# State-space loop of a two-layer vision model: the scan's state in one SBUF buffer of 463 columns per item

## The chip, the cores and the metric

The kernel runs on one core of one Trainium2 chip. A core has five engines with queues of their own: TensorE (PE) multiplies matrices, VectorE (DVE), ScalarE (ACT) and GpSimd (POOL) work elementwise, and SyncE (SP) issues DMAs. Engines are ordered against each other by semaphores. Data lies in SBUF or, for the results of PE among others, in PSUM, both with 128 partitions. The metric is device time in microseconds.

## The reference

Two layers, each a state-space block (a Mamba block) over images and a mixture of experts over their tokens. The change touches the recurrence of the state-space block alone, which is, for each image:

```python
def step(h, inputs):
    dt_t, B_t, C_t, u_t = inputs
    dA = jnp.exp(dt_t[:, :, None] * A)
    h = dA * h + (dt_t * u_t)[:, :, None] * B_t[:, None, :]
    y = jnp.einsum('bdn,bn->bd', h, C_t)
    return (h, y)
```

There are 4 images (sequences) of 2305 steps, 128 inner channels and 16 states per channel. All data is fp32.

## The kernel before

`phase_mamba(nc, a, g, l)` is the state-space block of layer `l`. A sequence is cut into five chunks (`CPB`) of 462 steps (`TC`), so a layer has 20 chunks (`NCH`). The 128 x 16 pairs of channel and state are spread over 16 items (`ITEMS`) of 128 partitions each: an item is a group of 32 channels and four states. Per chunk `k` and item `i` there are these steps, all on tiles of 128 x 462:

- ACT computes the decay exp(dt A) into one of five PSUM banks `state` (line 663, its loop from line 652).
- POOL computes `dbu` = (dt u) B from two rows of `rep` in SBUF, into a ring of four rows (line 740). It stays at most four items ahead of the scan.
- DVE runs the scan h = decay h + dbu over the 462 columns with one instruction. For the eleven items of `ON_DVE` the scan writes back into its PSUM bank and starts from a column of `carry` (line 858). For the five items of `ON_POOL` (1, 4, 7, 10, 13) it writes into `last` in SBUF, and starts from that buffer's own last column (line 855).
- The product with C, the readout: for the eleven items DVE multiplies the bank with rows of `rep` into `hc` in SBUF (line 844), two neighbouring items with one instruction of 924 columns where both are DVE's (five times a chunk), item 0 alone with 462. Ahead of it, a copy saves the bank's last column into `carry` for the next chunk (line 841). For the five others POOL multiplies `last` with a row of `rep` into `hcp` (line 735), three items behind its own `dbu`.
- PE sums the sixteen products over the states into `ysum` by matmuls with a selection matrix (lines 535 and 540).

`rep` holds, for two chunks by turns, the rows of dt, dt u, B and C replicated over the partitions; SP loads them by DMA one chunk ahead (`replicate_dt`, `replicate_bc`). Beside the items, ACT, PE and POOL prepare the inputs of chunk k + 2 (`prep_...`; POOL's part is one product, line 698), and DVE gates the chunk before (`gate`, line 821). The order of each engine's instructions is the order of the program; DVE's readout of a pair comes one item after the pair's second scan. At the start of each of the four sequences DVE zeroes the carries (lines 828 and 830).

In the setup of the first layer, `vector_weights` (line 213) multiplies two SBUF tiles of 128 x 128, twice for each layer's weights. In the second layer the buffers `hc`, `last`, `hcp` and `dbu` also hold rows of tokens ahead of the loop.

Of the kernel before, what the change touches and what calls it, by code (L numbers as in the profile page):

```python
# [60 lines left out]
def bank_user(k, i):  # L61
    n = k * ITEMS + i - 1
    while state_bank(*divmod(n, ITEMS)) != state_bank(k, i):
        n -= 1
    return divmod(n, ITEMS)


def hc_slot(k, n):
    i = ON_DVE[n]
    return (COPIES[-1] * k + GROUP[i]) % PAIR_SLOTS * 2 + SECOND[i]  # L70


def slot_user(k, n):
    g = k * ND + n - 1
    while hc_slot(*divmod(g, ND)) != hc_slot(k, n):
        g -= 1
    return g


# [185 lines left out]
def phase_mamba(nc, a, g, l):  # L265
# [4 lines left out]
    with ExitStack() as ctx:  # L270
# [30 lines left out]
        decay_ready, dbu_ready, scan_done, carry_done = sem("decay_ready"), sem("dbu_ready"), sem("scan_done"), sem("carry_done")  # L301
# [21 lines left out]
        if l == 0:  # L323
            tiles = x_tiles(nc, a, g, ctx, room, state[:, 2:5, :], ysum)
        else:
            flat = [x[0:TT, :, :].rearrange("p n c -> p (n c)") for x in (hc, last, hcp, dbu)]
            more = [flat[i][:, j * GT * C:(j + 1) * GT * C].rearrange("p (n c) -> p n c", n=GT)
                    for i, j in ((0, 0), (0, 1), (0, 2), (1, 0), (1, 1), (1, 2), (2, 0), (3, 0))]
            tiles = expert_tiles(nc, a, g, ctx, 0, room[0:TT, 0:NT * C].rearrange("p (n c) -> p n c", n=NT), more)
# [14 lines left out]
        def _(sp):  # L344
# [104 lines left out]
            if l == 0:  # L449
                sp.wait_ge(rows_zeroed, 1)  # L450
                zeros = hc[:, :, :].rearrange("p n c -> p (n c)")
# [5 lines left out]
        def _(pe):  # L457
# [66 lines left out]
            for k in range(NCH):  # L524
# [44 lines left out]
        def _(act):  # L569
# [118 lines left out]
        def _(pool):  # L688
# [34 lines left out]
            for pair in range(NCH // 2):  # L723
                for par in range(2):
# [33 lines left out]
        def _(dve):  # L758
            for s in (scan_done, carry_done, hc_ready, front_dve, added):
                dve.sem_inc(s, START)  # L760
# [65 lines left out]
            for b in range(B):  # L826
                dve.wait_ge(carry_done, START + COPIES[-1] * CPB * b)
# [1034 lines left out]
```

## Time and profile before

| | us |
|---|---|
| median of 3 runs | 1864.92 |
| lowest and highest run | 1864.27, 1867.18 |
| span of the profiled execution | 1861.4 |
| state-space loop of layer 0, first scan to last product | 481.87 |
| state-space loop of layer 1 | 483.75 |
| one chunk in the middle of a loop, first scan to first scan | 23.92 |

The profile shows one execution, from its first to its last instruction. Busy time is the time in which an engine worked on at least one instruction; a group's mean is the mean duration of one instruction. Instructions of one engine can overlap at their ends, so durations add up to more than the time from start to start.

### The profile page before, as it was taken

The numbers are of one execution on the slowest core, as the hardware profiler recorded it, in microseconds if no ns is written. First come the engines' busy times: TensorE is split into PE (matmuls) and PEld (weight loads), VectorE is DVE, ScalarE is ACT, GpSimd is POOL, SyncE is SP. The second block draws the span as 40 slices with busy tenths as digits, with TensorE's granted clock in tenths as the row PEclk, the third lists the DMA queues.
The fourth block names the chain that finished last, engine by engine and source line by source line (L and its number), as shares of the span: only waits on it lengthen the run. The fifth ranks groups of instructions, "written<-read, shape, count | busy, mean of one in ns | idle before, by whom it ended". The sixth has DMA issues, their size and how long they took to land. (4 is left out here: it accounts for less than half of the span.)

```text
span 1861.4 us, 22687 instructions
## 1 busy us (share of the span) xinstructions
PE 1570.8 (84%) x6468; PEld 980.9 (53%) x6469; DVE 1218.4 (65%) x2004; ACT 986.6 (53%) x1616; POOL 1158.1 (62%) x1136
## 2 busy tenths in 40 slices
PE   5788888888878999999982589888888868599996
PEld 3333333333348998888981234333333328466664
DVE  5899999999996621111115499999999997411112
ACT  4888888888641212222223788888888751112212
POOL 2699999999971002444445399999999982222310
PEclk8899999999998999999995699999999998599997
DMA  4898988888815116777755889888888834324313
GB/s 112 193 209 194 196 192 191 191 187 192 184 40 179 37 51 200 225 221 215 230 158 131 182 194 194 192 194 187 192 191 187 186 82 140 102 71 125 126 64 111
DMA packets 103395, 300.13 MB, mean 161 GB/s; under 512 B 18700, under 2 KB 74140, under 8 KB 92700
## 3 DMA queue, kind: packets, MB, share of 16 engines
q1 hardware_dynamic: 90760, 280.47, 62.1%
q0 software_dynamic: 12544, 18.63, 4.3%
q8 instruction: 35, 0.57, 0.1%
q14 instruction: 56, 0.46, 0.1%
HBM read 248.41 MB, written 49.19 MB: 160 GB/s over the span
## 5 line engine op out<-in xcount | busy, mean ns | idle before, releaser
L740 POOL TENSOR_TENSOR mamba_dbu<-mamba_rep 128x462 f32<-128x462 f32 x640 | 680.5, 1088 | 51.4 <-DMA mamba_rep<-bc_rows 25.2
L858 DVE TENSOR_TENSOR_SCAN mamba_state<-mamba_state,mamba_carry,mamba_dbu 128x462 f32<-128x462 f32 x440 | 500.4, 1169 | 17.6 <-POOL mamba_dbu L740 11.4
L540 PE MATMUL mamba_ysum<-mamba_hc,all_sel 128*128 128x462 f32 x880 | 399.3, 566 | 107.9 <-DVE mamba_hc L844 107.9
L663 ACT ACTIVATE mamba_state<-mamba_rep,all_m_acol 128x462 f32<-128x462 f32 x640 | 391.2, 639 | 177.7 <-DVE mamba_hc L844 122.9
L540 PEld LDWEIGHTS mamba_ysum<-mamba_hc,all_sel 128*128 128x128 f32 x880 | 161.1, 191 | 316.5 <-DVE mamba_hc L844 184.8
L844 DVE TENSOR_TENSOR mamba_hc<-mamba_state,mamba_rep 128x924 f32<-128x924 f32 (+1 forms) x240 | 247.0, 1029 | 0.0
L855 DVE TENSOR_TENSOR_SCAN mamba_last<-mamba_state,mamba_last,mamba_dbu 128x462 f32<-128x462 f32 x200 | 230.3, 1152 | 0.0
L1488 DVE TENSOR_TENSOR moe_h<-moe_sg,moe_up 128x512 f32<-128x512 f32 x62 | 42.6, 687 | 284.6 <-PE moe_up L1297 277.9
L735 POOL TENSOR_TENSOR mamba_hcp<-mamba_last,mamba_rep 128x462 f32<-128x462 f32 x200 | 214.5, 1073 | 4.8 <-DVE mamba_last L855 3.9
L535 PE MATMUL mamba_ysum<-mamba_hcp,all_sel 128*128 128x462 f32 x400 | 189.3, 555 | 0.0
L1258 POOL DMA_INDIRECT token_rows<-moe_eo,moe_row x44 | 69.8, 1586 | 134.8 <-ACT moe_eo L1431 123.9
L1242 POOL DMA_INDIRECT moe_xs<-normed_rows,moe_row x44 | 43.5, 989 | 151.3 <-DVEq L1579 83.1
L1737 POOL DMA_INDIRECT last_rows<-experts_eo,all_row x32 | 31.5, 985 | 153.0 <-DVE experts_eo L1712 153.0
L1688 ACT ACTIVATE experts_hT<-experts_hid,weights_b 128x432 f32<-128x432 f32 x64 | 39.7, 620 | 156.3 <-PE experts_hid L1662 156.3
L535 PEld LDWEIGHTS mamba_ysum<-mamba_hcp,all_sel 128*128 128x128 f32 x400 | 76.1, 191 | 81.5 <-issue 73.2
L1339 PE MATMUL moe_down<-weights_wd,moe_h 128*128 (+1 forms) x496 | 117.4, 380 | 0.9 <-ACT moe_eo L1431 0.9
L1671 PE MATMUL experts_down<-weights_w,experts_hT 128*108 128x256 f32 x512 | 112.5, 380 | 1.2 <-ACT experts_hT L1688 0.7
L1671 PEld LDWEIGHTS experts_down<-weights_w,experts_hT 128*108 128x108 f32 x512 | 87.9, 173 | 24.5 <-ACT experts_hT L1688 1.9
L1662 PE MATMUL experts_hid<-experts_xT,weights_w 128*128 128x432 f32 x256 | 97.0, 539 | 0.7 <-issue 0.7
L1339 PEld LDWEIGHTS moe_down<-weights_wd,moe_h 128*128 128x128 f32 x496 | 89.5, 190 | 10.9 <-issue 1.3
L663 ACT ACT_TABLE_LOAD x72 | 92.4, 1283 | 1.3
L1431 ACT ACTIVATE moe_eo<-moe_down,moe_weight 128x256 f32<-128x256 f32 x44 | 20.8, 473 | 136.0 <-PE moe_down L1339 136.0
(243 smaller groups left out, 2334.6 us busy)
## 6 DMA issues: line engine op xcount, KB each, us to landing
mamba_rep<-bc_rows SPq DMA_DIRECT2D x160, 462.0 KB, 14.0
mamba_rep<-dt_rows SPq DMA_DIRECT2D x160, 462.0 KB, 7.7
weights_wgu<-in_L_gu_dram SPq DMA_DIRECT2D x88, 512.0 KB, 4.4
dt_rows<-mamba_dd SPq DMA_DIRECT2D x160, 115.5 KB, 2.3
weights_w<-in_L_w_dram SPq DMA_DIRECT2D x16, 1024.0 KB, 8.2
mamba_xs<-seq_scratch SPq DMA_DIRECT2D x68, 116.0 KB, 9.7
normed_rows<-xn SPq DMA_DIRECT2D x16, 288.0 KB, 6.3
weights_wd<-in_L_wd_dram SPq DMA_DIRECT2D x8, 512.0 KB, 9.1
```

The source lines that it names most:

```text
L535: nc.tensor.matmul(ysum[:, 0:TC], sel[:, i % NG, :], hcp[:, (NP_ * k + n) % HCP, :], start=False, stop=end).then_inc(hcp_summed, 1)
L540: nc.tensor.matmul(ysum[:, 0:TC], sel[:, i % NG, :], hc[:, hc_slot(k, n), :], start=False, stop=end).then_inc(hc_summed, 1)
L663: nc.scalar.activation(state[:, state_bank(k, i), 0:TC], rep[:, par * REP_ROWS + i % NG, :], ACT.Exp, scale=m["acol"][:, i:i + 1]).then_in ...
L735: pool.tensor_tensor(hcp[:, (NP_ * k + n) % HCP, :], last[:, n, :], rep[:, first + 3 * NG + i // NG, :], ALU.mult).then_inc(hcp_ready, 1)
L740: pool.tensor_tensor(dbu[:, i % 4, :], rep[:, first + NG + i % NG, :], rep[:, first + 2 * NG + i // NG, :], ALU.mult).then_inc(dbu_ready, 1)
L844: nc.vector.tensor_tensor(hc[:, slot:slot + width, :], state[:, bank:bank + width, 0:TC], c_rep.broadcast_to([P, width, TC]), ALU.mult).th ...
L855: nc.vector.tensor_tensor_scan(last[:, n, :], bank, dbu[:, i % 4, :], last[:, n, TC - 1:TC], ALU.mult, ALU.add).then_inc(scan_done, 1)
L858: nc.vector.tensor_tensor_scan(bank, bank, dbu[:, i % 4, :], carry[:, i:i + 1], ALU.mult, ALU.add).then_inc(scan_done, 1)
L1258: pool.indirect_dma_start(out=g["to"][r % 2][:, :], out_offset=bass.IndirectOffsetOnAxis(ap=row[:, r:r + 1], axis=0), in_=eo[:, r % 2, :], ...
L1339: mm = nc.tensor.matmul(down[:, 0:C], h[:, par, f * P:(f + 1) * P], weights, start=(f == 0), stop=(f == FC0 - 1), skip_group_check=True)
L1662: mm = nc.tensor.matmul(hid[:, f % 2, 0:CAP], w1[:, par, k, f * P:(f + 1) * P], xT[:, par, k, :], start=(k == 0), stop=(k == 1))
L1671: mm = nc.tensor.matmul(down[0:CT, i % 2, 0:C], hT[:, f, i * CT:(i + 1) * CT], w2[:, par, f, :], start=(f == 0), stop=(f == FC1 - 1))
```

## The change

The buffers `hc`, `hcp`, `last` and `carry` go. In their place stands `slots`, with 463 columns for each of the sixteen items. The scan of every item reads its decay from PSUM and writes columns 1 to 462 of its slot (`now`); it starts from column 462, which the chunk before left there. The product with C reads columns 1 to 462 and writes columns 0 to 461 (`past`), in place, so that column 462 keeps the state for the next chunk. PE reads `past`. The copies into `carry` go. The PSUM banks are used as a plain ring of five, free again after the scan of five items back. A scan now waits until PE has summed the same item of the chunk before, and the rings' own waits go. The diff, cut where names and unused helpers go:

```diff
-COPIES = tuple(sum(n in ON_DVE and not SECOND[n] for n in range(i + 1)) for i in range(ITEMS))
-GROUP = tuple(COPIES[i] - 1 for i in range(ITEMS))
-PAIR_SLOTS = 3
...
-HCP, HCD = 5, 2 * PAIR_SLOTS
-
-def state_bank(k, i):
-    return 4 if i in ON_POOL else (COPIES[-1] * k + GROUP[i]) % 2 * 2 + SECOND[i]
...
-        dbu, hc = sb("dbu", [P, 4, TC]), sb("hc", [P, HCD, TC])
-        hcp, last = sb("hcp", [P, HCP, TC]), sb("last", [P, NP_, TC])
-        carry = sb("carry", [P, ITEMS])
+        dbu, slots = sb("dbu", [P, 4, TC]), sb("slots", [P, ITEMS, TC + 1])
+        now, past = slots[:, :, 1:TC + 1], slots[:, :, 0:TC]
...
-            flat = [x[0:TT, :, :].rearrange("p n c -> p (n c)") for x in (hc, last, hcp, dbu)]
...
+            flat = slots[0:TT, :, :].rearrange("p n c -> p (n c)")
...
-                        nc.tensor.matmul(ysum[:, 0:TC], sel[:, i % NG, :], hcp[:, (NP_ * k + n) % HCP, :],
+                        nc.tensor.matmul(ysum[:, 0:TC], sel[:, i % NG, :], past[:, i, :],
                                          start=False, stop=end).then_inc(hcp_summed, 1)
...
-                        nc.tensor.matmul(ysum[:, 0:TC], sel[:, i % NG, :], hc[:, hc_slot(k, n), :],
+                        nc.tensor.matmul(ysum[:, 0:TC], sel[:, i % NG, :], past[:, i, :],
                                          start=False, stop=end).then_inc(hc_summed, 1)
...
-                        chunk, free = bank_user(k, i)
-                        if free in ON_POOL:
-                            act.wait_ge(scan_done, START + ITEMS * chunk + free + 1)
-                        else:
-                            act.wait_ge(hc_ready, START + ND * chunk + ON_DVE.index(LAST_OF[free]) + 1)
-                        nc.scalar.activation(state[:, state_bank(k, i), 0:TC], rep[:, par * REP_ROWS + i % NG, :], ACT.Exp,
+                        act.wait_ge(scan_done, START + ITEMS * k + i + 1 - BANKS)
+                        nc.scalar.activation(state[:, (ITEMS * k + i) % BANKS, 0:TC], rep[:, par * REP_ROWS + i % NG, :], ACT.Exp,
                                              scale=m["acol"][:, i:i + 1]).then_inc(decay_ready, 1)
...
                         pool.wait_ge(scan_done, START + ITEMS * k + i + 1)
-                        pool.wait_ge(hcp_summed, START + NP_ * k + n + 1 - HCP)
-                        pool.tensor_tensor(hcp[:, (NP_ * k + n) % HCP, :], last[:, n, :], rep[:, first + 3 * NG + i // NG, :],
+                        pool.tensor_tensor(past[:, i, :], now[:, i, :], rep[:, first + 3 * NG + i // NG, :],
                                            ALU.mult).then_inc(hcp_ready, 1)
...
-                pool.memset(hc[:, :, :], 0.0).then_inc(rows_zeroed, 1)
+                pool.memset(slots[:, 0, :], 0.0).then_inc(rows_zeroed, 1)
...
-                dve.wait_ge(carry_done, START + COPIES[-1] * CPB * b)
-                nc.vector.memset(carry[:, :], 0.0).then_inc(carry_zeroed, 1)
+                dve.wait_ge(hc_ready, START + ND * CPB * b)
                 dve.wait_ge(hcp_ready, START + NP_ * CPB * b)
-                nc.vector.memset(last[:, :, TC - 1], 0.0).then_inc(carry_zeroed, 1)
+                nc.vector.memset(slots[:, :, TC], 0.0).then_inc(carry_zeroed, 1)
...
                         dve.wait_ge(scan_done, START + ITEMS * k + end)
-                        nc.vector.tensor_copy(carry[:, i:end], state[:, bank:bank + width, TC - 1]).then_inc(carry_done, 1)
-                        dve.wait_ge(hc_summed, START + max(slot_user(k, m) for m in range(n, n + width)) + 1)
                         c_rep = rep[:, c_rows + i // NG:c_rows + (end - 1) // NG + 1, :]
-                        nc.vector.tensor_tensor(hc[:, slot:slot + width, :], state[:, bank:bank + width, 0:TC],
+                        nc.vector.tensor_tensor(past[:, i:end, :], now[:, i:end, :],
                                                 c_rep.broadcast_to([P, width, TC]), ALU.mult).then_inc(hc_ready, width)
...
                         if i in ON_POOL:
-                            n = ON_POOL.index(i)
-                            dve.wait_ge(hcp_ready, START + NP_ * k + n + 1 - NP_)
-                            nc.vector.tensor_tensor_scan(last[:, n, :], bank, dbu[:, i % 4, :],
-                                                         last[:, n, TC - 1:TC], ALU.mult, ALU.add).then_inc(scan_done, 1)
+                            dve.wait_ge(hcp_summed, START + NP_ * (k - 1) + ON_POOL.index(i) + 1)
                         else:
-                            nc.vector.tensor_tensor_scan(bank, bank, dbu[:, i % 4, :],
-                                                         carry[:, i:i + 1], ALU.mult, ALU.add).then_inc(scan_done, 1)
+                            dve.wait_ge(hc_summed, START + ND * (k - 1) + ON_DVE.index(i) + 1)
+                        nc.vector.tensor_tensor_scan(now[:, i, :], state[:, (ITEMS * k + i) % BANKS, 0:TC], dbu[:, i % 4, :],
+                                                     slots[:, i, TC:TC + 1], ALU.mult, ALU.add).then_inc(scan_done, 1)
```

## Rows read from the trace of the kernel before

**Rows 1.** The page's head and part 1: busy us of each engine.

```profile
span 1861.4 us, 22687 instructions
...
PE 1570.8 (84%) x6468; PEld 980.9 (53%) x6469; DVE 1218.4 (65%) x2004; ACT 986.6 (53%) x1616; POOL 1158.1 (62%) x1136
```

**Rows 2.** Busy time by stage: both state-space loops, then one chunk of the first.

```profile
core 0: us, PE busy (x) PEld busy (x) DVE busy (x) ACT busy (x) POOL busy (x), PEclk, DMA share, GB/s
66.61:548.48 481.87, 410.66 (x996) 179.99 (x994) 478.40 (x586) 381.54 (x577) 455.33 (x435) 0.99 0.84 181
1052.61:1536.36 483.75, 412.26 (x1000) 181.14 (x998) 478.50 (x586) 380.76 (x576) 455.98 (x437) 0.99 0.84 180
...
380.77:404.69 23.92, 21.07 (x54) 9.37 (x53) 23.89 (x31) 19.49 (x30) 22.85 (x23) 1.00 0.89 192
```

**Rows 3.** Groups by line and shape, four chunks, 332.92 to 428.78 us: busy, mean ns.

```profile
L740 POOL TENSOR_TENSOR mamba_dbu<-mamba_rep 128x462 f32<-128x462 f32 x65 | 69.4, 1087 | 3.8 <-DMA mamba_rep<-bc_rows 2.0 <-DVE mamba_state L858 0.2
L858 DVE TENSOR_TENSOR_SCAN mamba_state<-mamba_state,mamba_carry,mamba_dbu 128x462 f32<-128x462 f32 x44 | 50.0, 1169 | 0.0
...
L844 DVE TENSOR_TENSOR mamba_hc<-mamba_state,mamba_rep 128x924 f32<-128x924 f32 x21 | 23.3, 1110 | 0.0
L855 DVE TENSOR_TENSOR_SCAN mamba_last<-mamba_state,mamba_last,mamba_dbu 128x462 f32<-128x462 f32 x20 | 23.0, 1152 | 0.0
L735 POOL TENSOR_TENSOR mamba_hcp<-mamba_last,mamba_rep 128x462 f32<-128x462 f32 x20 | 21.4, 1069 | 0.1
...
L698 POOL TENSOR_TENSOR mamba_dd<-mamba_dd,mamba_u 128x462 f32<-128x462 f32 x4 | 4.3, 1080 | 0.0
```

**Rows 4.** Timeline of DVE, 340.5 to 345.5 us: start, duration, instruction, count.

```profile
340.53 2.25 DVE L858 TENSOR_TENSOR_SCAN mamba_state<-mamba_state,mamba_carry,mamba_dbu 128x462 f32<-128x462 f32 x2
342.69 1.16 DVE L855 TENSOR_TENSOR_SCAN mamba_last<-mamba_state,mamba_last,mamba_dbu 128x462 f32<-128x462 f32 x1
343.76 0.13 DVE L841 COPY mamba_carry<-mamba_state 128x2 f32<-128x2 f32 x1
343.81 1.11 DVE L844 TENSOR_TENSOR mamba_hc<-mamba_state,mamba_rep 128x924 f32<-128x924 f32 x1
344.84 1.18 DVE L858 TENSOR_TENSOR_SCAN mamba_state<-mamba_state,mamba_carry,mamba_dbu 128x462 f32<-128x462 f32 x1
```

**Rows 5.** Timeline of POOL, the same stretch.

```profile
339.68 1.17 POOL L735 TENSOR_TENSOR mamba_hcp<-mamba_last,mamba_rep 128x462 f32<-128x462 f32 x1
340.80 3.25 POOL L740 TENSOR_TENSOR mamba_dbu<-mamba_rep 128x462 f32<-128x462 f32 x3
344.00 1.01 POOL L735 TENSOR_TENSOR mamba_hcp<-mamba_last,mamba_rep 128x462 f32<-128x462 f32 x1
344.96 1.01 POOL L740 TENSOR_TENSOR mamba_dbu<-mamba_rep 128x462 f32<-128x462 f32 x1
```

**Rows 6.** Timeline of DVE in the setup, 18.4 to 19.1 us, POOL idle.

```profile
18.63 0.48 DVE L213 TENSOR_TENSOR all_m_wu<-mamba_rep 128x128 f32<-128x128 f32 x2
```

**Rows 7.** Timeline of DVE and POOL late in the setup, 62.1 to 65.3 us.

```profile
62.12 1.00 POOL L698 TENSOR_TENSOR mamba_dd<-mamba_dd,mamba_u 128x462 f32<-128x462 f32 x1 [3.35 <-DMA mamba_rep<-dt_rows]
...
62.15 1.12 DVE L213 TENSOR_TENSOR all_m_wu<-mamba_rep 128x128 f32<-128x128 f32 x1
...
63.08 1.21 POOL L740 TENSOR_TENSOR mamba_dbu<-mamba_rep 128x462 f32<-128x462 f32 x1
...
63.08 2.22 POOL L740 TENSOR_TENSOR mamba_dbu<-mamba_rep 128x462 f32<-128x462 f32 x2
63.19 1.25 DVE L213 TENSOR_TENSOR all_m_wu<-mamba_rep 128x128 f32<-128x128 f32 x1
```

**Rows 8.** Groups of DVE by line and shape, whole span: products of 462 columns.

```profile
L844 DVE TENSOR_TENSOR mamba_hc<-mamba_state,mamba_rep 128x462 f32<-128x462 f32 x40 | 25.1, 628 | 0.0
...
L771 DVE TENSOR_TENSOR mamba_ab<-mamba_ab,mamba_rr 128x462 f32<-128x462 f32 x4 | 2.6, 641 | 1.9 <-ACT mamba_ab L602 1.8
```

**Rows 9.** Timeline of POOL at the start of a chunk, 354.3 us.

```profile
354.35 1.16 POOL L740 TENSOR_TENSOR mamba_dbu<-mamba_rep 128x462 f32<-128x462 f32 x1 [0.81 <-DMA mamba_rep<-bc_rows]
```

More of the change, by code:

```diff
@@ L48 @@
 SECOND = tuple(i in ON_DVE and i - 1 in ON_DVE for i in range(ITEMS))
-COPIES = tuple(sum(n in ON_DVE and not SECOND[n] for n in range(i + 1)) for i in range(ITEMS))
-GROUP = tuple(COPIES[i] - 1 for i in range(ITEMS))
-PAIR_SLOTS = 3
 LAST_OF = tuple(i + 1 if FIRST[i] else i for i in range(ITEMS))
 SUM_ORDER = tuple(sorted(range(ITEMS), key=lambda i: LAST_OF[i] + 2 if i in ON_DVE else i + 3.1))
-HCP, HCD = 5, 2 * PAIR_SLOTS
-def state_bank(k, i):
-    return 4 if i in ON_POOL else (COPIES[-1] * k + GROUP[i]) % 2 * 2 + SECOND[i]
[L61 to L77, printed above, removed]
 AT_SILU, AT_EXP, AT_ONE, AT_BC, AT_LN, AT_U, AT_DTU, AT_Y, AT_ADD, AT_DD = 1, 4, 5, 6, 9, 9, 15, 2, 5, 13
@@ L300, in phase_mamba @@
         front_mm, front_act, front_pool, front_dve = sem("front_mm"), sem("front_act"), sem("front_pool"), sem("front_dve")
-        decay_ready, dbu_ready, scan_done, carry_done = sem("decay_ready"), sem("dbu_ready"), sem("scan_done"), sem("carry_done")
+        decay_ready, dbu_ready, scan_done = sem("decay_ready"), sem("dbu_ready"), sem("scan_done")
         hc_ready, hc_summed, carry_zeroed = sem("hc_ready"), sem("hc_summed"), sem("carry_zeroed")
@@ L325, in phase_mamba @@
         else:
-            flat = [x[0:TT, :, :].rearrange("p n c -> p (n c)") for x in (hc, last, hcp, dbu)]
-            more = [flat[i][:, j * GT * C:(j + 1) * GT * C].rearrange("p (n c) -> p n c", n=GT)
-                    for i, j in ((0, 0), (0, 1), (0, 2), (1, 0), (1, 1), (1, 2), (2, 0), (3, 0))]
+            flat = slots[0:TT, :, :].rearrange("p n c -> p (n c)")
+            more = [flat[:, j * GT * C:(j + 1) * GT * C].rearrange("p (n c) -> p n c", n=GT) for j in range(NT // GT)]
             tiles = expert_tiles(nc, a, g, ctx, 0, room[0:TT, 0:NT * C].rearrange("p (n c) -> p n c", n=NT), more)
@@ L450, in _ @@
                 sp.wait_ge(rows_zeroed, 1)
-                zeros = hc[:, :, :].rearrange("p n c -> p (n c)")
+                zeros = slots[:, 0, :]
                 for dst in (g["xs"], *g["to"]):
@@ L758, in _ @@
         def _(dve):
-            for s in (scan_done, carry_done, hc_ready, front_dve, added):
+            for s in (scan_done, hc_ready, front_dve, added):
                 dve.sem_inc(s, START)
@@ L826, in _ @@
             for b in range(B):
-                dve.wait_ge(carry_done, START + COPIES[-1] * CPB * b)
-                nc.vector.memset(carry[:, :], 0.0).then_inc(carry_zeroed, 1)
+                dve.wait_ge(hc_ready, START + ND * CPB * b)
                 dve.wait_ge(hcp_ready, START + NP_ * CPB * b)
-                nc.vector.memset(last[:, :, TC - 1], 0.0).then_inc(carry_zeroed, 1)
+                nc.vector.memset(slots[:, :, TC], 0.0).then_inc(carry_zeroed, 1)
                 for c in range(CPB):
                     k = b * CPB + c
-                    dve.wait_ge(carry_zeroed, b * 2 + 2)
+                    dve.wait_ge(carry_zeroed, b + 1)
                     dve.wait_ge(rep_loaded, 16 * NS * (k + 1))
@@ L838, in read_out @@
                         end = LAST_OF[i] + 1
-                        n, width, bank, slot = ON_DVE.index(i), end - i, state_bank(k, i), hc_slot(k, ON_DVE.index(i))
+                        width = end - i
                         dve.wait_ge(scan_done, START + ITEMS * k + end)
-                        nc.vector.tensor_copy(carry[:, i:end], state[:, bank:bank + width, TC - 1]).then_inc(carry_done, 1)
-                        dve.wait_ge(hc_summed, START + max(slot_user(k, m) for m in range(n, n + width)) + 1)
                         c_rep = rep[:, c_rows + i // NG:c_rows + (end - 1) // NG + 1, :]
-                        nc.vector.tensor_tensor(hc[:, slot:slot + width, :], state[:, bank:bank + width, 0:TC],
+                        nc.vector.tensor_tensor(past[:, i:end, :], now[:, i:end, :],
                                                 c_rep.broadcast_to([P, width, TC]), ALU.mult).then_inc(hc_ready, width)
@@ L850, in _ @@
                         dve.wait_ge(dbu_ready, done + 1)
-                        bank = state[:, state_bank(k, i), 0:TC]
                         if i in ON_POOL:
-                            n = ON_POOL.index(i)
-                            dve.wait_ge(hcp_ready, START + NP_ * k + n + 1 - NP_)
-                            nc.vector.tensor_tensor_scan(last[:, n, :], bank, dbu[:, i % 4, :],
-                                                         last[:, n, TC - 1:TC], ALU.mult, ALU.add).then_inc(scan_done, 1)
-                        else:
-                            nc.vector.tensor_tensor_scan(bank, bank, dbu[:, i % 4, :],
-                                                         carry[:, i:i + 1], ALU.mult, ALU.add).then_inc(scan_done, 1)
+                            dve.wait_ge(hcp_summed, START + NP_ * (k - 1) + ON_POOL.index(i) + 1)
+                        else:
+                            dve.wait_ge(hc_summed, START + ND * (k - 1) + ON_DVE.index(i) + 1)
+                        nc.vector.tensor_tensor_scan(now[:, i, :], state[:, (ITEMS * k + i) % BANKS, 0:TC], dbu[:, i % 4, :],
+                                                     slots[:, i, TC:TC + 1], ALU.mult, ALU.add).then_inc(scan_done, 1)
                         if i == AT_Y:
```

## Prediction, made before the changed kernel ran

> **What bounds the kernel now.** I read the busy shares first, then the loop as a whole and one of its chunks, then the order of instructions on the two fullest engines, and last the one place of this trace where those two meet in the way that the change brings.
>
> The page's first part [rows 1] names PE (84%), but that is a mean over stages. The view of stages [rows 2] isolates the two state-space loops, 481.87 and 483.75 us long, 965.6 of the span's 1861.4: DVE is busy 99% of each, POOL 94%, PE 85%, ACT 79%. In a single chunk (20 to a loop) DVE is busy 23.89 of 23.92 us and POOL 22.85. So a chunk lasts as long as DVE's list of instructions, and POOL is within 1.1 us of being the bound itself. DMA (0.89 of the chunk) shows only as a short wait of POOL at a chunk's start [rows 9], and DVE hardly ever waits for it.
>
> What DVE's list is made of stands in [rows 3] and in order in [rows 4]: two scans of a pair (340.53), one scan of a POOL item (342.69), the carry copy, the product with C on 924 columns, the next scan at 344.84. From start to start that is 1.08, 1.08, 1.07, 0.05 and 1.03 us: 4.31 for three items. The copy costs 0.05 and not its 0.13, since it overlaps its neighbours. POOL's list for three items is three products dbu and one readout [rows 5]: 340.80 to 344.00 for the three, 0.96 for the readout. An operation of POOL takes about 1.01 or 1.17 us, and the next starts some 0.05 before its end. Per chunk: 16 x 1.087 + 5 x 1.069 + 1.080 = 23.8 us of durations [rows 3], less 22 x 0.05 of overlap = **22.7 us** when POOL never waits.
>
> **The change, part by part.**
>
> *Copies gone.* Six copies a chunk at 0.05 us = 0.3 us of DVE's path [rows 4].
>
> *Scan writes SBUF, not PSUM.* Eleven scans a chunk go over to what the five POOL items do already: 1.152 instead of 1.169 us [rows 3], 0.017 x 11 = 0.2 us saved.
>
> *Product reads SBUF, not PSUM.* By itself: a product from PSUM and SBUF takes 628 ns on 462 columns, one with both inputs in SBUF 641 [rows 8]. Six instructions x 0.013 = 0.1 us lost. So DVE's own list would fall from 23.92 to about 23.5 us. That is what the change shows at first sight, and it is not what I forecast.
>
> *What the product's new place does to POOL.* Before, each DVE instruction of the loop had one input in PSUM. After, the product reads the state row and the C row from SBUF, while POOL reads two SBUF rows nearly all the time. The trace has this meeting in the setup, at line 213, a DVE product of 128 columns with both inputs in SBUF. With POOL idle two of them take 0.48 us together [rows 6]. Beside a busy POOL they take 1.12 and 1.25 [rows 7], and the ends tell why: POOL's operation ends at 63.12, the first product at 63.27; POOL's next ends at 64.29, the second product at 64.44. Each waits until the running POOL operation is through and finishes 0.15 us behind it. POOL pays too: its operation at 63.08 ends 1.17 after its predecessor, against 1.12 from end to end for the slower kind of POOL operation (339.68 to 340.80 [rows 5]); so 0.05 us for a product whose 128 columns last 0.13 us at the product's slope (0.48 us per 462 columns, from 1.110 - 0.628 [rows 3, 8]). DVE got its turn at both boundaries although POOL had its next operation queued.
>
> The Trainium skill states this as a rule: in "SBUF — State Buffer", section "Who interferes with whom", a DVE instruction with two SBUF inputs contends with a GpSimd instruction that reads SBUF, and the one that comes second blocks until the first is through. The rows agree that the second one blocks, but show less than whole instructions added up: by the rule's letter the sum would be rival 2's, by the rows it is the following.
>
> So DVE and POOL take turns for the product. A 924-column product pushes POOL by 0.05 + (924 - 128) columns at 0.48/462 = 0.05 + 0.83 = 0.87 us, the single one of item 0 (462 columns) by 0.05 + 0.35 = 0.39. Bounds, since no row shows a long product beside POOL: from below 0.83 (handover wholly hidden), from above its full duration and the 0.15, 1.26 us (0.78 for the single). I take 0.87, as the only rows of a handover give it. A gain I exclude: two readers that take turns cannot beat two that don't meet.
>
> *POOL's readout in place.* Two of five readouts take 1.17 and three 1.01 (mean 1.069 [rows 3]; both kinds in [rows 5]), the same items in each chunk, so it goes with the operands' place. The new rows lie elsewhere: all fast would be -0.3 us a chunk, all slow +0.5. I take +0.15.
>
> *New waits.* A scan now waits until PE has summed its item one chunk earlier, on DVE's queue in front of all later scans and products. What it waits for lies a whole chunk, some 24 us, back in PE's queue, so it costs nothing; PE has 2.9 us idle in a chunk [rows 2] as cover. If that were gone it would be PE's delay. The wait before the memset at each of four sequences now is for a product that has just begun instead of its copy: under 1.1 us x 8 in the whole kernel. ACT's exponentials wait for a scan five items back instead of a product, which is earlier. SP's queue and its order don't change.
>
> *Sum.* Three items now cost POOL about 4.2 us and DVE 4.26 without copies and waits. With turns: a product must wait for the POOL operation under way, and POOL's next waits for the product. Take a product that ends at 0. DVE runs three scans, 3.24 us, and POOL three operations, about 3.15. The product then asks just after POOL began its fourth, waits for it until 4.2, and pushes the fifth by 0.87. Period 4 x 1.04 + 0.87 = about 5.0 instead of 4.31, with POOL never idle: **POOL becomes the bound**, by the turns it must give and not by its own work. Per chunk: 22.7 + 5 x 0.87 + 0.39 + 0.15 = **27.6 us**. Loading a chunk's rows, nearly late today [rows 9], gets 3.7 us more and stays hidden; so do the 8.8 us by which the two loops exceed 40 x 23.92, stalls at the layers' starts. Both loops: 40 x 27.6 = 1104, against 965.6 [rows 2]: **+138 us**. Nothing outside the loops changes by more than a microsecond or two (the memset of the zero rows is smaller). The span goes from 1861.4 [rows 1] to 2000; the median of the runs, 1864.9, is 3.5 above the profiled span, so 2003.
>
> With the bounds: low 22.4 + 5 x 0.83 + 0.35 = 26.9 us a chunk, +110, 1975; high 23.2 + 5 x 1.26 + 0.78 = 30.3, +245, 2110.
>
> **The rivals.**
>
> 1. *Faster: no taking of turns in the loop.* If a product of DVE reads both rows without meeting POOL, only 23.5 us of DVE's list is left, POOL's 22.7 stays hidden, and 40 x -0.4 = -16 us: 1849. For it: other DVE instructions on SBUF and PSUM run beside POOL for the whole loop at steady durations. Against it: line 213, whose two waits end with POOL's operations to within 0.01 us of each other [rows 7]. It decides at any push below 0.2 us a product, since POOL's slack today is 1.2 us in six products.
>
> 2. *Slower still: whole instructions added up.* If neither side's start-up is hidden, a chunk is POOL's 23.8 of durations and the products' 5 x 1.11 + 0.63 = 6.2: 30.0 us, 1200 for both loops, +234, 2099. For it: POOL's operations have a fixed part that may have to be run again after a wait. Against it: the 0.05 us in [rows 7].
>
> 3. *Only DVE waits.* POOL's push of 0.05 may be all there is, if POOL goes on between DVE's columns. Then DVE bounds: 23.5 plus six waits of half an operation, 0.52 each, = 26.6; 1065, +99, 1964. For it: that push is small. Against it: a product that could share would not have waited for the end.
>
> 4. *The change does less than it says.* The copies are gone for certain; effects that cancel to within 0.2% are left as a remainder.
>
> **How the numbers follow.** Forecast (2003, own range 1975 to 2060) 0.68; rival 1 0.07; rival 2 0.13; rival 3 0.10; remainder 0.02. A difference under 0.2% (about 4 us) can't be told from no change here. Faster 0.07, same 0.02, slower 0.91. The range takes in the forecast with its bounds and rival 2, 0.81 together, which reaches from 1975 to 2100; I set its lower end at 1970.
>
> **What would show it.** A chunk of the loop (first scan to first scan) of about 27.6 us. DVE's product on 924 columns near 1.9 us instead of 1.11 (it starts, waits about 0.8, ends about 1.0 behind a POOL operation), its scans unchanged at 1.15. One POOL operation in four stretched by about 0.9, POOL busy over 95% of a chunk, its waits for C rows gone. If products stay at 1.11, rival 1 is right; if they stretch and POOL's operations don't, rival 3; a chunk of 30 with gaps at each handover is rival 2. The forecast is wrong if POOL keeps two or more operations ahead of a waiting product (then DVE's waits grow and the time goes beyond the range), or if PE, less busy, is granted a slower clock than the 0.99 of the loops [rows 2] and becomes the bound.

## The result, and the profile after

| | before | after |
|---|---|---|
| median, us (4 runs each) | 1865.86 | 2005.04 |
| lowest and highest, us | 1864.27, 1867.18 | 2004.17, 2005.88 |
| ratio to before, 95% interval | | 1.0741 [1.0726, 1.0756] |
| span of the profiled execution, us | 1861.4 | 2002.4 |
| both state-space loops, us | 965.6 | 1106.7 |

The changed kernel is 7.4% slower. The forecast was 2003 us, in a range of 1970 to 2100.

Page of the changed kernel, head and part 1; it answers to [rows 1]:

```profile
span 2002.4 us, 22243 instructions
...
PE 1608.1 (80%) x6468; PEld 993.5 (50%) x6469; DVE 1353.0 (68%) x1756; ACT 988.2 (49%) x1616; POOL 1338.6 (67%) x1136
```

Its busy time by stage: both loops, then one chunk, 425.62 to 453.14 us (columns: stage, us, busy time and count of PE, PEld, DVE, ACT, POOL; granted clock; DMA share; GB/s). It answers to [rows 2]:

```profile
core 0: us, PE busy (x) PEld busy (x) DVE busy (x) ACT busy (x) POOL busy (x), PEclk, DMA share, GB/s
64.03:616.92 552.89, 431.62 (x999) 186.93 (x997) 547.49 (x463) 382.43 (x577) 547.07 (x436) 0.96 0.73 158
1123.96:1677.78 553.82, 434.53 (x1000) 188.43 (x998) 547.03 (x463) 381.43 (x576) 547.93 (x437) 0.95 0.73 157
...
425.62:453.14 27.52, 21.48 (x53) 9.31 (x52) 27.42 (x24) 21.25 (x33) 27.52 (x23) 1.00 0.78 167
```

The loops are 141.1 us longer, and the span is 141.0 longer: outside the loops nothing changed. A chunk takes 27.52 us here, and POOL is busy in all of it. DVE is at 27.42, but not all of that is work: its products count their waits as busy. ACT is busy for as long as before (763.9 us in both loops, against 762.3) and PE for 43 us more (866.1 against 822.9); neither is near the loops' 1106.7 us.

Its groups in four chunks, 370.42 to 481.14 us (shapes, count, busy us, mean ns), against [rows 3]:

```profile
L703 POOL TENSOR_TENSOR mamba_dbu<-mamba_rep 128x462 f32<-128x462 f32 x65 | 72.9, 1147 | 0.0
L815 DVE TENSOR_TENSOR_SCAN mamba_slots<-mamba_state,mamba_slots,mamba_dbu 128x462 f32<-128x462 f32 x64 | 71.2, 1156 | 0.0
...
L698 POOL TENSOR_TENSOR mamba_slots<-mamba_slots,mamba_rep 128x462 f32<-128x462 f32 x20 | 36.9, 1847 | 0.0
L804 DVE TENSOR_TENSOR mamba_slots<-mamba_slots,mamba_rep 128x924 f32<-128x924 f32 x21 | 36.6, 1744 | 0.5
```

The scans are unchanged (1.156 us). DVE's product on 924 columns went from 1.110 to 1.744 us on the mean, POOL's readout from 1.069 to 1.847, its dbu from 1.087 to 1.147. In both loops DVE's idle time grew only from 8.7 to 12.2 us and POOL's fell from 54.3 to 11.7: the loss lies inside the instructions.

The timeline of one group shows how, DVE first, then POOL (start, us, instruction); it answers to [rows 4, 5] and has the pattern of [rows 7]:

```profile
414.84 1.88 DVE L804 TENSOR_TENSOR mamba_slots<-mamba_slots,mamba_rep 128x924 f32<-128x924 f32 x1
416.65 3.31 DVE L815 TENSOR_TENSOR_SCAN mamba_slots<-mamba_state,mamba_slots,mamba_dbu 128x462 f32<-128x462 f32 x3
419.88 1.89 DVE L804 TENSOR_TENSOR mamba_slots<-mamba_slots,mamba_rep 128x924 f32<-128x924 f32 x1
421.69 1.17 DVE L815 TENSOR_TENSOR_SCAN mamba_slots<-mamba_state,mamba_slots,mamba_dbu 128x462 f32<-128x462 f32 x1
```

```profile
417.55 2.12 POOL L703 TENSOR_TENSOR mamba_dbu<-mamba_rep 128x462 f32<-128x462 f32 x2
419.63 1.16 POOL L663 TENSOR_TENSOR mamba_dd<-mamba_dd,mamba_u 128x462 f32<-128x462 f32 x1
420.75 1.89 POOL L698 TENSOR_TENSOR mamba_slots<-mamba_slots,mamba_rep 128x462 f32<-128x462 f32 x1
```

DVE hands out its product at 419.88. POOL began an operation at 419.63 and ends it at 420.79; the product ends at 421.77, 0.98 us behind it. POOL's next operation starts at 420.75 and takes 1.89 us where an undisturbed one of its kind takes 1.00: 0.88 us more. From product to product DVE needs 419.88 - 414.84 = 5.04 us, against 4.31 before.

### The profile page after: what moved, and what is told of

Same layout as the page of the kernel before. It is cut to its first block and busy times, and to the rows that moved or that the text cites. A ratio compares the mean times of both kernels' runs of the same rounds, so it can differ in the third digit from the quotient of the medians.

```text
span 2002.4 us, 22243 instructions
## 1 busy us (share of the span) xinstructions
PE 1608.1 (80%) x6468; PEld 993.5 (50%) x6469; DVE 1353.0 (68%) x1756; ACT 988.2 (49%) x1616; POOL 1338.6 (67%) x1136
## 5 line engine op out<-in xcount | busy, mean ns | idle before, releaser
L815 DVE TENSOR_TENSOR_SCAN mamba_slots<-mamba_state,mamba_slots,mamba_dbu 128x462 f32<-128x462 f32 x640 | 712.4, 1157 | 19.9 <-POOL mamba_dbu L703 12.7
L703 POOL TENSOR_TENSOR mamba_dbu<-mamba_rep 128x462 f32<-128x462 f32 x640 | 707.6, 1132 | 15.8 <-issue 10.6
L509 PE MATMUL mamba_ysum<-mamba_slots,all_sel 128*128 128x462 f32 x880 | 415.1, 585 | 171.1 <-DVE mamba_slots L804 171.0
L804 DVE TENSOR_TENSOR mamba_slots<-mamba_slots,mamba_rep 128x924 f32<-128x924 f32 (+1 forms) x240 | 397.2, 1655 | 4.5 <-DVE mamba_slots L815 0.5
L698 POOL TENSOR_TENSOR mamba_slots<-mamba_slots,mamba_rep 128x462 f32<-128x462 f32 x200 | 368.6, 1843 | 1.5 <-DVE mamba_slots L815 1.5
L509 PEld LDWEIGHTS mamba_ysum<-mamba_slots,all_sel 128*128 128x128 f32 x880 | 161.6, 195 | 388.9 <-DVE mamba_slots L804 272.0
L504 PE MATMUL mamba_ysum<-mamba_slots,all_sel 128*128 128x462 f32 x400 | 192.1, 562 | 0.0
L504 PEld LDWEIGHTS mamba_ysum<-mamba_slots,all_sel 128*128 128x128 f32 x400 | 78.3, 196 | 83.0 <-issue 79.1
L498 PE MATMUL mamba_ysum<-mamba_u,all_m_diag 128*128 128x462 f32 x80 | 43.7, 630 | 67.2 <-DVE mamba_y L784 67.2
L1254 PE MATMUL moe_gate<-moe_xrT,weights_wgu 128*128 128x128 f32 x704 | 85.9, 275 | 3.1 <-DMA weights_wgu<-in_L_gu_dram 3.1
```

Of the source, the lines that this page charges most:

```text
L504: nc.tensor.matmul(ysum[:, 0:TC], sel[:, i % NG, :], past[:, i, :], start=False, stop=end).then_inc(hcp_summed, 1)
L509: nc.tensor.matmul(ysum[:, 0:TC], sel[:, i % NG, :], past[:, i, :], start=False, stop=end).then_inc(hc_summed, 1)
L698: pool.tensor_tensor(past[:, i, :], now[:, i, :], rep[:, first + 3 * NG + i // NG, :], ALU.mult).then_inc(hcp_ready, 1)
L703: pool.tensor_tensor(dbu[:, i % 4, :], rep[:, first + NG + i % NG, :], rep[:, first + 2 * NG + i // NG, :], ALU.mult).then_inc(dbu_ready, 1)
L804: nc.vector.tensor_tensor(past[:, i:end, :], now[:, i:end, :], c_rep.broadcast_to([P, width, TC]), ALU.mult).then_inc(hc_ready, width)
L815: nc.vector.tensor_tensor_scan(now[:, i, :], state[:, (ITEMS * k + i) % BANKS, 0:TC], dbu[:, i % 4, :], slots[:, i, TC:TC + 1], ALU.mult, ...
```

## The experiments

Two theories about those 141 us stand against each other. **Turns**: a DVE product with two SBUF inputs and a POOL operation run one after the other. **Form**: the odd row length, the product's shift in place or the scans' new waits are slow. A third question is the price: what one meeting costs, and whether it is always the same.

### One input of the product moved back to PSUM

```diff
-                        nc.vector.tensor_tensor(past[:, i:end, :], now[:, i:end, :],
-                                                c_rep.broadcast_to([P, width, TC]), ALU.mult).then_inc(hc_ready, width)
+                        bank = state_bank(k, i)
+                        nc.vector.tensor_tensor(past[:, i:end, :], now[:, i:end, :],
+                                                state[:, bank:bank + width, 0:TC], ALU.mult).then_inc(hc_ready, width)
```

The banks are handed out by `state_bank`, and ACT waits for them, as in the kernel before.

> The changed kernel with one operand moved: DVE's product reads its state row from the SBUF slot as before, but its second factor from the item's PSUM bank (which still holds the decay) instead of the C row in SBUF. So the output is not the model's (states times decay instead of C). For this the PSUM banks are given out and freed as in the kernel before the change. Buffer of 463 columns, product in place, no copies, the scans' new waits: all kept. Theory of turns (a DVE product with two SBUF inputs and a POOL operation run one after the other): no meeting is left, DVE's own list bounds again, a chunk takes 23.5 us, the product on 924 columns 1.11 us, POOL's operations 1.0 to 1.17, total about 1849. Rival (the odd row length, the shift in place or the new waits cost the time): a chunk stays near 27.6 us and the total near 2005.

Measured: 1858.64 us, 0.9957 of before [0.9944, 0.997]. Both loops of this run by stage, and its product on 924 columns:

```profile
64.71:543.92 479.21, 413.48 (x1000) 181.85 (x998) 470.31 (x463) 380.40 (x576) 454.64 (x437) 0.99 0.84 182
1049.48:1529.81 480.33, 412.98 (x1000) 181.26 (x998) 470.41 (x463) 380.92 (x576) 454.58 (x437) 0.99 0.84 181
```

```profile
L823 DVE TENSOR_TENSOR mamba_slots<-mamba_slots,mamba_state 128x924 f32<-128x924 f32 x200 | 218.8, 1094 | 4.5 <-DVE mamba_slots L834 0.5
```

The whole loss is gone, and the buffer of 463 columns, the shift in place and the waits are all still there: so the form does not cost the time, the second SBUF input does. DVE's busy time in the loops is 940.7 us against 956.9, so its list fell by 0.4 us a chunk as worked out for rival 1. The total fell by less than the 16 us that this makes: the loops are 959.5 us long, 6.1 shorter. DVE waits more, as the run with ACT's copies below shows for the same chunk length.

### Two of five pairs meet POOL, then one

On the kernel of the experiment above:

```diff
+                        c_rep = rep[:, c_rows + i // NG:c_rows + (end - 1) // NG + 1, :].broadcast_to([P, width, TC])
...
-                                                state[:, bank:bank + width, 0:TC], ALU.mult).then_inc(hc_ready, width)
+                                                c_rep if i in (5, 11) else state[:, bank:bank + width, 0:TC],
+                                                ALU.mult).then_inc(hc_ready, width)
```

> As the run before in this list, but two of a chunk's five pair products (items 5 and 6, 11 and 12) read the C rows from SBUF again; the other three and the single one read their PSUM bank (their output is not the model's). Theory of turns with a price per product: POOL 22.7 + 2 x 0.87 = 24.4 us a chunk, DVE 23.5 plus two waits of up to 1 us, so 24.5 to 25.5, in total 1887 to 1927. The two products near 1.9 us, the three others 1.11. Rival (two meetings fit into the slack that POOL has, or any meeting at all brings the whole loss): 1850 or 2005.

Measured: 1921.6 us, 1.0285 [1.0258, 1.0311]: between the two ends, so the loss goes with the number of meetings, but near the upper end of what the turns gave. Banks and waits are those of the experiment above, so what comes back comes from the C rows alone. Why it is so much was not forecast. The products on PSUM take 1.10 us; of the 80 that meet POOL, 17 are 3.5 us long or longer. One of them, DVE and then POOL:

```profile
255.06 2.22 DVE L836 TENSOR_TENSOR_SCAN mamba_slots<-mamba_state,mamba_slots,mamba_dbu 128x462 f32<-128x462 f32 x2
257.20 3.54 DVE L824 TENSOR_TENSOR mamba_slots<-mamba_slots,mamba_rep 128x924 f32<-128x924 f32 x1
260.67 1.17 DVE L836 TENSOR_TENSOR_SCAN mamba_slots<-mamba_state,mamba_slots,mamba_dbu 128x462 f32<-128x462 f32 x1
```

```profile
254.45 3.24 POOL L722 TENSOR_TENSOR mamba_dbu<-mamba_rep 128x462 f32<-128x462 f32 x3
257.66 1.15 POOL L717 TENSOR_TENSOR mamba_slots<-mamba_slots,mamba_rep 128x462 f32<-128x462 f32 x1
258.77 0.99 POOL L722 TENSOR_TENSOR mamba_dbu<-mamba_rep 128x462 f32<-128x462 f32 x1
261.91 1.00 POOL L722 TENSOR_TENSOR mamba_dbu<-mamba_rep 128x462 f32<-128x462 f32 x1 [2.15 <-DVE mamba_slots L836]
```

The product is handed out at 257.20, while POOL's third dbu runs. At that one's end POOL goes on with its readout (257.66) and one more dbu (258.77), both at their usual length, and only when POOL itself must wait for a scan, at 259.76, does the product run; it ends at 260.74, again 0.98 us behind. So DVE did not get its turn at the boundary. All 17 were of the pair of items 5 and 6, so each of the two pairs was made to meet alone (`i == 5`, then `i == 11`):

> As the run with two meeting pairs, but only the pair of items 5 and 6 reads its C rows from SBUF; all other products of DVE read PSUM (their output is not the model's). There, 17 of the 80 meeting products waited for three or four POOL operations instead of one, all of them of this pair. If this pair's place in the chunk is what lets POOL keep its turn, long waits (over 2.4 us) appear here again, and the total is 1880 to 1900. If turns always change at the next boundary: POOL 22.7 + 0.87 = 23.6, DVE 23.5 plus one wait of at most 1 us, so 23.6 to 24.5 us a chunk, total 1855 to 1887, no product over 2.1 us.

> The same with the pair of items 11 and 12 alone. It had no long wait in the run with two pairs. If the place decides, none here: 23.6 to 24.5 us a chunk, total 1855 to 1887. If long waits come wherever POOL has work in hand and meetings are rare, they appear here as well, and the total is near that of the other pair.

Measured: 1894.66 us, 1.0165 [1.0139, 1.019], with the pair of 5 and 6; 1869.89 us, 1.0029 [1.0012, 1.0046], with the pair of 11 and 12. The 40 meeting products of each (min/median/max ns):

```profile
L824 DVE TENSOR_TENSOR mamba_slots<-mamba_slots,mamba_rep x40: 1089/1228/4509, 78.1 to 1540.6; 128x924 f32<-128x924 f32 x40
```

```profile
L824 DVE TENSOR_TENSOR mamba_slots<-mamba_slots,mamba_rep x40: 1090/1226/5311, 87.9 to 1545.1; 128x924 f32<-128x924 f32 x40
```

Six products of the first and four of the second waited for three POOL operations or more, three others of the second for two. Long waits come at both places, so the place alone doesn't decide, and my reading of the two-pair run was wrong. The totals are not alike, though: by the medians the first pair costs 30 us over the kernel before and the second 6. The counts of these two traces don't explain that, as the traced executions took 1879.87 and 1876.71 us.

In 29 of the 30 long waits of the three runs the product ran where POOL itself had to stop: 25 times for a scan, which stood behind the product on DVE, as above, and four times for the DMA of the B and C rows. None of the products that waited for one operation met such a stop. So a product that missed its turn mostly got it only when POOL had nothing to run. In the changed kernel itself no product waited for more than one operation: of its 240, 234 ran behind the first, six met none, and the longest took 1.9 us. What makes POOL give the turn away at the next boundary there, and not always here, is open; how far POOL was into its operation doesn't separate the two kinds (in the two-pair run a product handed out 0.67 us into a dbu of 1.15 us waited for three operations, another at 0.68 us for one).

### The products one item at a time

```diff
-                        nc.vector.tensor_tensor(past[:, i:end, :], now[:, i:end, :],
-                                                c_rep.broadcast_to([P, width, TC]), ALU.mult).then_inc(hc_ready, width)
+                        for j in range(i, end):
+                            nc.vector.tensor_tensor(past[:, j, :], now[:, j, :], rep[:, c_rows + j // NG, :],
+                                                    ALU.mult).then_inc(hc_ready, 1)
```

> The changed kernel with each pair's product on 924 columns cut into two on 462, so eleven products a chunk instead of six. If DVE and POOL alternate strictly, the second product of a pair waits for one more POOL operation: POOL's sum is 22.7 + 11 x 0.39 = 27.0, but DVE's becomes 17.3 (scans) + 11 x 0.54 + 0.54 (gate) + waits of about 1.6 a pair and 0.5 for the single, 29 to 32 us a chunk, total 2060 to 2180. If DVE keeps its turn while it has products queued: 27.0 to 27.7 us a chunk, total 1980 to 2010.

Measured: 2088.82 us, 1.1187 [1.1165, 1.1208], so a mean of 1190.9 / 40 = 29.8 us a chunk. DVE, then POOL:

```profile
489.16 2.38 DVE L804 TENSOR_TENSOR mamba_slots<-mamba_slots,mamba_rep 128x462 f32<-128x462 f32 x2
491.47 3.31 DVE L815 TENSOR_TENSOR_SCAN mamba_slots<-mamba_state,mamba_slots,mamba_dbu 128x462 f32<-128x462 f32 x3
494.70 2.26 DVE L804 TENSOR_TENSOR mamba_slots<-mamba_slots,mamba_rep 128x462 f32<-128x462 f32 x2
```

```profile
489.65 1.40 POOL L698 TENSOR_TENSOR mamba_slots<-mamba_slots,mamba_rep 128x462 f32<-128x462 f32 x1
491.01 1.55 POOL L703 TENSOR_TENSOR mamba_dbu<-mamba_rep 128x462 f32<-128x462 f32 x1
492.71 2.23 POOL L703 TENSOR_TENSOR mamba_dbu<-mamba_rep 128x462 f32<-128x462 f32 x2 [0.15 <-DVE mamba_slots L815]
```

The two products of a pair take 2.38 us together, and two POOL operations beside them are stretched (1.40 and 1.55), where the changed kernel stretches one: DVE does not keep its turn for the second product, POOL goes in between. Eleven handovers of 462 columns, instead of five of 924 and one of 462, cost 1190.9 - 1106.7 = 84 us more. It is DVE that bounds here, by its waits; POOL now waits for scans.

### Rows of 464 columns, and the C rows moved by two

```diff
-        dbu, slots = sb("dbu", [P, 4, TC]), sb("slots", [P, ITEMS, TC + 1])
+        dbu, slots = sb("dbu", [P, 4, TC]), sb("slots", [P, ITEMS, TC + 2])
```

> The changed kernel with slots of 464 columns instead of 463. In the changed kernel two of POOL's five readouts a chunk (items 1 and 7) take 1.16 us when undisturbed and three take 1.00; I think that an operation of POOL takes 1.16 where its two inputs start at the same offset within 16 bytes. With rows of 464 none of the five starts so: all five take 1.00, and since POOL bounds the chunk it falls by 2 x 0.16 to 27.3 us, the total by 13 to 1992. If the offset is not the cause, or POOL not the bound, 2005 stays.

Measured: 2003.58 us, no difference from the changed kernel (1.0734 [1.0713, 1.0755] of before). The five readouts of a chunk, of the changed kernel and then of this one:

```profile
428.60 1.56 POOL L698 TENSOR_TENSOR mamba_slots<-mamba_slots,mamba_rep 128x462 f32<-128x462 f32 x1
...
433.32 1.88 POOL L698 TENSOR_TENSOR mamba_slots<-mamba_slots,mamba_rep 128x462 f32<-128x462 f32 x1
...
438.37 2.03 POOL L698 TENSOR_TENSOR mamba_slots<-mamba_slots,mamba_rep 128x462 f32<-128x462 f32 x1
...
443.41 1.87 POOL L698 TENSOR_TENSOR mamba_slots<-mamba_slots,mamba_rep 128x462 f32<-128x462 f32 x1
...
448.28 1.88 POOL L698 TENSOR_TENSOR mamba_slots<-mamba_slots,mamba_rep 128x462 f32<-128x462 f32 x1
```

```profile
429.48 1.55 POOL L698 TENSOR_TENSOR mamba_slots<-mamba_slots,mamba_rep 128x462 f32<-128x462 f32 x1
...
434.21 1.87 POOL L698 TENSOR_TENSOR mamba_slots<-mamba_slots,mamba_rep 128x462 f32<-128x462 f32 x1
...
439.25 1.88 POOL L698 TENSOR_TENSOR mamba_slots<-mamba_slots,mamba_rep 128x462 f32<-128x462 f32 x1
...
444.13 2.04 POOL L698 TENSOR_TENSOR mamba_slots<-mamba_slots,mamba_rep 128x462 f32<-128x462 f32 x1
...
449.17 1.88 POOL L698 TENSOR_TENSOR mamba_slots<-mamba_slots,mamba_rep 128x462 f32<-128x462 f32 x1
```

Taking off what the product beside them costs (0.39 us for the first, 0.88 for the others), readouts 1 and 3 are of the slow kind in the changed kernel, 1 and 4 here: 1.17 against 1.00. Which one is slow moved with the row length, but two of five stayed slow. My rule was too narrow. Worked out afterwards, with the buffers' starts taken as equal: the state row's place less the C row's, within 16 bytes, is 0 or 4 for each of these four slow ones and 8 or 12 for the six others.

To see if the offset is worth something where POOL bounds, the next run keeps the slots of 464 columns and also moves the B and C rows by two columns. The rows then have gaps between them, and their DMAs write them one by one and no longer as one stretch:

```diff
-        rep = sb("rep", [P, 2 * REP_ROWS, TC])
+        rep = sb("rep", [P, 2 * REP_ROWS, TC + 2])
...
-                        pool.tensor_tensor(dbu[:, i % 4, :], rep[:, first + NG + i % NG, :], rep[:, first + 2 * NG + i // NG, :],
+                        pool.tensor_tensor(dbu[:, i % 4, :], rep[:, first + NG + i % NG, 0:TC], rep[:, first + 2 * NG + i // NG, 2:TC + 2],
```

> The changed kernel with all rows of rep and slots 464 columns long, and the B and C rows starting two columns further in than the dt rows, so that no two inputs of POOL's products dbu, and of at most two of the five readouts, start at the same offset within 16 bytes. If the offset is what makes half of POOL's operations 1.16 us instead of 1.00, all dbu take 1.00: 8 x 0.16 and some 2 x 0.16 less a chunk, 26.0 us, total about 1940. DVE's part (23.5 plus waits) may then bound at 26 to 27. If the offset is not the cause: 2005.

Measured: 1948.94 us, 1.0462 [1.0444, 1.0481] of before: 56 us under the changed kernel. POOL's dbu and readouts (min/median/max ns):

```profile
L703 POOL TENSOR_TENSOR mamba_dbu<-mamba_rep x640: 990/1001/1947, 63.4 to 1614.9; 128x462 f32<-128x462 f32 x160
```

```profile
L698 POOL TENSOR_TENSOR mamba_slots<-mamba_slots,mamba_rep x200: 991/998/1887, 68.3 to 1616.4; 128x462 f32<-128x462 f32 x100
```

The medians are 1.00 us for both kinds; what is longer was stretched by a product. The offsets of both kinds are 8 or 12 here by the count above. The loops take 1047.4 us, 26.2 a chunk. POOL's list fell by 10 operations (eight dbu, two readouts) x 0.16 us x 40 chunks = 64 us, and the loops by 1106.7 - 1047.4 = 59: most of it comes back, which shows a second time that POOL bounds the changed kernel.

### The copies off DVE without a second SBUF input

On the kernel before the change:

```diff
...
+                            act.wait_ge(hc_ready, START + ND * ((group - 2) // COPIES[-1]) + ON_DVE.index(own[-1]) + 1)
+                            nc.scalar.activation(carry[:, own[0]:own[-1] + 1], state[:, at:at + len(own), TC - 1],
+                                                 ACT.Copy).then_inc(carry_done, 1)
+                            act.wait_ge(carry_done, START + group - 1)
...
-                        nc.vector.tensor_copy(carry[:, i:end], state[:, bank:bank + width, TC - 1]).then_inc(carry_done, 1)
```

> The kernel before the change with one thing of its aim done in another way: the copies of the carry go from DVE to ACT (six small copies a chunk, each before the exponential that overwrites the bank), and the first chunk of a sequence starts from a zero column. Products still read PSUM, so nothing of DVE meets POOL. DVE's list falls by 6 x 0.05 us: a chunk of 23.6 us, total about 1853. Rival: ACT's copies delay the exponentials, DVE waits for them, and the total is 1865 or more.

Measured: 1859.17 us, 0.9969 of before [0.9959, 0.998]. Both loops by stage, then POOL's dbu with what it sat idle for and who waited for it:

```profile
65.58:544.92 479.34, 411.39 (x998) 180.26 (x996) 470.80 (x463) 397.88 (x695) 452.90 (x436) 0.99 0.84 182
1052.07:1531.72 479.65, 409.90 (x1000) 179.09 (x998) 470.91 (x463) 397.62 (x694) 454.64 (x437) 1.00 0.84 182
```

```profile
L749 POOL TENSOR_TENSOR mamba_dbu<-mamba_rep x640: 989/1106/1227, 62.6 to 1525.3; 128x462 f32<-128x462 f32 x160
...
  DMA mamba_rep<-bc_rows: 33.9, 28
...
  DVE mamba_state L868: 15.6, 9
```

DVE's busy time fell by 15.2 us (941.7 against 956.9), as it should, but the loops only by 6.6. POOL waited 33.9 us for the B and C rows, against 25.2 in the kernel before, and DVE 15.6 us for POOL, against 11.4 (6.1 against 1.1 of it between a loop's first scan and its end): with chunks of 23.6 us the DMA of the rows comes late now and then. ACT's copies (0.16 us each) hardly delayed DVE: within the loops it waited 6.9 us for ACT's exponentials, against 5.9. One more run took the offset rows as well, to let POOL catch up:

> The kernel before the change with ACT's carry copies, and the B and C rows starting two columns further in, in rows of 464 columns, so that POOL's dbu products take 1.00 us instead of 1.00 and 1.17 by turns. DVE bounds with 23.58 us a chunk; with ACT's copies alone some chunks were up to 0.6 us longer, where POOL had waited for the DMA of the B and C rows at the chunk's start and did not catch up. If POOL, 1.3 us a chunk quicker, catches up, nearly all chunks take 23.58: total 1850 to 1855, 0.6 to 0.8% under the kernel before. If the DMA's landing itself sets those chunks: 1859, as with the copies alone.

Measured: 1857.35 us, 0.9962 of before [0.9949, 0.9974].

```profile
64.15:544.72 480.57, 413.60 (x1000) 181.28 (x1000) 470.78 (x463) 397.63 (x695) 432.70 (x437) 0.99 0.89 182
1047.41:1527.04 479.63, 409.26 (x1000) 179.87 (x999) 470.85 (x463) 397.39 (x694) 433.36 (x437) 1.00 0.89 182
```

```profile
L749 POOL TENSOR_TENSOR mamba_dbu<-mamba_rep x640: 995/1004/1025, 62.3 to 1520.6; 128x462 f32<-128x462 f32 x160
...
  DMA mamba_rep<-bc_rows: 57.2, 35
```

All dbu take 1.00 us. Of the five readouts the second and fourth take 1.17 us and the others 1.00, which the count of offsets gives as well. DVE's wait for POOL shrank to 5.0 us in four places; 27 of the 34 chunks from a layer's third to its last but one take 23.57 to 23.65 us, against 22 with the copies alone. But two chunks at the layers' starts got longer: the first of layer 0 (29.0 against 26.6 us), where DVE waits 5.3 instead of 3.0 us for ACT's exponentials, and the second of layer 1 (26.0 against 24.7), where it waits 2.3 instead of 1.0 us for POOL. The DMA engines are busier for the same bytes (0.89 against 0.84), and POOL waits 57.2 us for the rows. The intervals of the two runs overlap, so the offset is worth nothing that can be told here. Both are 0.3 to 0.4% under the kernel before, and so faster than the changed one by about 7%.

## Why the prediction was right, and where a step missed

**The bound.** That DVE set the chunk's 23.92 us and POOL came 1.1 us behind held: with one factor of the product in PSUM the chunk follows DVE's shorter list (23.57 us in many chunks of the first experiment), with both in SBUF it follows POOL (the run with 464 columns and moved rows).

**The copies and the scans.** The sum of 0.4 us a chunk off DVE's list came out, 16.2 us of busy time in the run with PSUM products, but its terms did not. The copies alone were worth 15.2 us of busy time, 0.38 a chunk and not 0.3 (the run with ACT's copies). The scans into SBUF take 1.160 us on the mean in the run with PSUM products and 1.157 in the changed kernel, against 1.164 for all scans before: 0.1 a chunk at most, and not 0.2. The product's loss of 0.1 did not show: the six products of the changed kernel that met nobody took 1.09 to 1.12 us, where products from PSUM took 1.11 before. None of this moves the forecast: DVE's own list no longer bounds the changed kernel.

**The meeting.** The step that decided the sign came from two instructions of the setup [rows 7], and the loop repeats it: the wait for the POOL operation under way, an end 0.98 us behind it (0.15 + 0.83 was the sum), POOL's push of 0.88 for the long product (0.87) and 0.39 for the single (0.39). The price is thus smaller than the product's 1.10 us: its end lies 0.98 us behind POOL's, and POOL loses 0.88; which part of either instruction runs under the other, no run shows.

By the Trainium skill ("SBUF — State Buffer", section "Who interferes with whom") a VectorE instruction with two SBUF inputs contends with a GpSimd instruction that reads SBUF, and one with at most one SBUF input, outside the two-port modes, does not. The runs agree: with one input moved to PSUM the long product took 1.09 us and the loss was gone. In the same section the Trainium skill has the ports that the two engines share held under an exclusive lock, and the order of issue decide who blocks. By whole instructions added up that would be rival 2's 2099 us, and 2005 was measured. Some products also waited for POOL operations that began after them (17 of 80 in the two-pair run), so the order of issue does not settle every turn here.

**The sum.** POOL's list and the pushes were to make 27.6 us a chunk; the loops show 1106.7 / 40 = 27.7, and 27.52 in the chunk above. Two terms missed, and by luck nearly cancelled. The readouts in place were given 0.15 us more a chunk, 6 us in all, and got nothing: two of five are slow as before. The stalls at the layers' starts were to vanish in the longer chunk; yet the first chunk took 30.2 us in layer 0 and 31.2 in layer 1, some 6 us that the sum did not have.

**The product's duration.** 1.9 us was forecast for each long product; the mean is 1.74, as some are handed out later in POOL's operation and wait less. POOL's push is the same for them, so the time is not touched.

**The rivals.** Rival 1 is refuted by the product's durations, rival 3 by POOL's stretched operations, rival 2 by the sizes. The event named as what would make the forecast wrong, POOL keeping several operations ahead of a waiting product, did not come in the changed kernel but did in three of the others. For its staying away the forecast had only the two handovers of the setup, and the later runs show that a handover at the next boundary is not the rule everywhere: in this the forecast had luck.

**PE's clock** went from a granted 0.99 to 0.96 and 0.95 on the mean of the two loops (1.00, the level of 2.4 GHz, in the chunk above), and PE still has 6 us of a chunk to spare, so it did not come to bound.

## What to carry to other kernels

Count the SBUF inputs of each VectorE instruction before moving an operand out of PSUM: next to a busy GpSimd, a second one made the two engines take turns here, and a saving of 0.4 us a chunk on VectorE's list ended in a chunk that is 27.52 - 23.92 = 3.6 us longer. Look for the meeting anywhere in the trace, in the setup too, and read what the two ends have to do with each other; two instructions were enough for the price of a meeting, though not for whether the turn always changes at the next boundary. Where two engines are both near the bound, add up each one's list with what the other takes from it.

## What the runs showed of the hardware that was not expected

- GpSimd does not always hand over at the next boundary. With every product meeting it, 234 of 240 products waited for one operation and none for more; with one or two meetings a chunk, 17 of 80, 6 of 40 and 7 of 40 waited for two to five operations and so took up to 5.3 us. In 29 of these 30 the product ran where GpSimd had to stop for a scan or a DMA. Why GpSimd kept its turn is open.
- A GpSimd product of two SBUF rows of 462 fp32 takes 1.00 or 1.17 us; in the kernel before, the dbu of each of the 16 items and each of the five readouts is of the same kind in all 40 chunks. The offset of the two inputs within 16 bytes, with the buffers' starts taken as equal, goes with it in every readout and dbu looked at: 0 or 4 is slow, 8 or 12 fast. Where GpSimd bounded, taking all to the fast kind gave 56 us.
